# First half of the queries projected ahead of the keys, with the loads in that order and LoRA's B handled late

## The edit

TensorE projects the first half of the queries first (with the first piece of Wq in two loads of 512 KB), then the keys; the load queue takes the two Wq pieces ahead of Wk, which becomes one load, and LoRA's B goes behind the last piece of Wq. VectorE rotates and turns these queries ahead of the keys. ScalarE copies the turned keys to group 1 alone, VectorE to group 3. The values' part ahead of the scores shrinks from two slices to one. GpSimd divides the first exponentials before it splits LoRA's B. The queries' and keys' results lie in other banks, and the second half of the values waits for the products of the queries' second rotation. ScalarE rounds the last 256 columns of the context's second batch alone; before, VectorE took 128 of them.

```diff
--- before.py
+++ after.py
@@ -55,7 +55,6 @@
 QUARTER = HALF // 2
 
 CTX_LAST = [slice(0, HALF), slice(HALF, HALF + QUARTER), slice(HALF + QUARTER, E)]
-LAST_SPLIT = E - P
 OUT_PIECES = [(0, HALF // 2), (HALF // 2, HALF), (HALF + HALF // 2, HALF // 2)]
 A_COLS = 2 * LORA_R
 WO_PIECES = [(0, 2 * P), (2 * P, 4 * P), (6 * P, 2 * P)]
@@ -173,7 +172,7 @@
         XT = [None, [bank[0], bank[1]], [bank[2], bank[3], bank[4]]]
         MTP = bank[6]
         XP = [bank[0], bank[1]]
-        QP, KP, VP = [bank[6], bank[7]], bank[7], [bank[1], bank[0]]
+        QP, KP, VP = [bank[7], bank[0]], bank[6], [bank[1], bank[0]]
         SCO = [bank[2], bank[3], bank[4], bank[5]]
         score_banks = banks[:, 2 * HALF:6 * HALF].rearrange("p (b h n) -> p b h n", b=B, h=2)
         PTP = [[bank[6], bank[6]], [bank[2], bank[4]]]
@@ -187,7 +186,8 @@
         s_cst, s_x = sem("ident_ready"), sem("x_params_ident_and_mask_loaded")
         s_ctx = [sem(f"ctx{c}_loaded") for c in range(KT - 1 + len(CTX_LAST))]
         s_wq = [sem(f"wq{c}_loaded") for c in range(4)]
-        s_wk, s_wv = [sem(f"wk{c}_loaded") for c in range(2)], sem("wv_loaded")
+        s_wq0 = [sem(f"wq0_half{c}_loaded") for c in range(2)]
+        s_wk, s_wv = sem("wk_loaded"), sem("wv_loaded")
         s_wo = [sem(f"wo{c}_loaded") for c in range(4)]
         s_qw, s_scl, s_bia = sem("qw_loaded"), sem("scales_loaded"), sem("bias_loaded")
         s_aT, s_bT = sem("aT_loaded"), sem("bT_loaded")
@@ -228,7 +228,8 @@
         s_rp = sem("rotation_products")
         s_rk = sem("rotated")
         s_qT = sem("qT_ready")
-        s_kTo, s_kTp = sem("keys_of_own_group_turned"), sem("keys_of_group_ahead_copied")
+        s_kTo = sem("keys_of_own_group_turned")
+        s_kTp, s_kTd = sem("keys_of_group_0_copied"), sem("keys_of_group_2_copied")
         s_z = sem("masked_exponentials_zeroed")
         s_pe = sem("even_probabilities_ready")
         s_s = sem("scores_done")
@@ -312,21 +313,23 @@
             for j, cols in enumerate(CTX_LAST):
                 c0, c1 = B * cols.start, B * cols.stop
                 sp.dma_start(last_words[:, c0:c1], ctx_last[:, c0:c1]).then_inc(s_ctx[KT - 1 + j], 16)
-            for c in range(2):
-                ks = slice(4 * c, 4 * c + 4)
-                sp.dma_start(wk[:, ks, :], wk_in[:, ks, :]).then_inc(s_wk[c], 16)
-
             for c in range(4):
                 h, kk = divmod(c, 2)
                 ks = slice(4 * kk, 4 * kk + 4)
+                if c == 0:
+                    for part in range(2):
+                        two = slice(2 * part, 2 * part + 2)
+                        sp.dma_start(wq[:, h, two, :], wq_in[c, :, two]).then_inc(s_wq0[part], 16)
+                    continue
                 sp.dma_start(wq[:, h, ks, :], wq_in[c]).then_inc(s_wq[c], 16)
-                if c == 0:
-                    sp.dma_start(bTs[:, :], bT).then_inc(s_bT, 16)
+                if c == 1:
+                    sp.dma_start(wk[:, :, :], wk_in).then_inc(s_wk, 16)
                 if c == 2:
                     sp.dma_start(wv[:, :, :], wv_in).then_inc(s_wv, 16)
+            sp.dma_start(bTs[:, :], bT).then_inc(s_bT, 16)
             sp.dma_start(aTs[:, :, :], aT.rearrange("p (k n) -> p k n", k=KT)).then_inc(s_aT, 16)
 
-            sp.wait_ge(s_u8, B * (KT - 1) + 4)
+            sp.wait_ge(s_u8, B * (KT - 1) + 3)
             sp.wait_ge(s_u8a, 5)
             for c in range(4):
                 sp.dma_start(wo[:, 2 * c:2 * c + 2, :], wo_in[c]).then_inc(s_wo[c], 16)
@@ -384,7 +387,7 @@
             act.wait_ge(s_ctx[KT], 16)
             quantise_second(KT - 1, CTX_LAST[1])
             act.wait_ge(s_ctx[KT + 1], 16)
-            quantise_second(KT - 1, slice(CTX_LAST[2].start, LAST_SPLIT))
+            quantise_second(KT - 1, CTX_LAST[2])
             for j, done in enumerate((1, 3)):
                 act.wait_ge(s_nt, done)
                 nc.scalar.activation(x1T[:, 4 * j:4 * j + 4, :], XT[1][j][:, :], ACT.Copy).then_inc(s_x1T, 1)
@@ -392,9 +395,7 @@
             deviation(1)
             nc.scalar.activation(warm[:, :], warm[:, :], ACT.Exp).then_inc(s_warm, 1)
             act.wait_ge(s_kTo, 1)
-            for g in (1, 3):
-                nc.scalar.activation(kT[g * TG:(g + 1) * TG, 0, :], kT[(g - 1) * TG:g * TG, 1, :],
-                                     ACT.Copy).then_inc(s_kTp, 1)
+            nc.scalar.activation(kT[TG:2 * TG, 0, :], kT[0:TG, 1, :], ACT.Copy).then_inc(s_kTp, 1)
 
             def exponent(a, h):
                 act.wait_ge(s_sub, 2 * a + 2 - h)
@@ -468,6 +469,14 @@
             pool.wait_ge(s_xp, len(LAST_PIECES))
             for a in range(A):
                 nc.gpsimd.memset(eS[:, a, :, 0, :, TG:2 * TG], 0.0).then_inc(s_z, 1)
+            def divide_even(a):
+
+                e4 = of_parity(eS, 0, a)
+                pool.wait_ge(s_inv, 2 * a + 2)
+                nc.gpsimd.tensor_tensor(e4, e4, rinv[:, a, 0].unsqueeze(3).to_broadcast([P, B, R, TG]),
+                                        ALU.mult).then_inc(s_pe, 1)
+
+            divide_even(0)
             pool.wait_ge(s_bT, 16)
             nc.gpsimd.tensor_copy(bF[:, :], bTs[:, :]).then_inc(s_bh, 1)
             pool.wait_ge(s_bh, 1)
@@ -475,14 +484,6 @@
                 rows = slice(q * P // 4, (q + 1) * P // 4)
                 nc.gpsimd.tensor_tensor(bF[rows, :], bTs[rows, :], bF[rows, :], ALU.subtract).then_inc(s_bF, 1)
             pool.wait_ge(s_bF, 2)
-            def divide_even(a):
-
-                e4 = of_parity(eS, 0, a)
-                pool.wait_ge(s_inv, 2 * a + 2)
-                nc.gpsimd.tensor_tensor(e4, e4, rinv[:, a, 0].unsqueeze(3).to_broadcast([P, B, R, TG]),
-                                        ALU.mult).then_inc(s_pe, 1)
-
-            divide_even(0)
             pool.wait_ge(s_rk, 3)
             pool.wait_ge(s_aT, 16)
             nc.gpsimd.tensor_copy(aF[:, :, 0:LORA_R], aTs[:, :, :]).then_inc(s_aF, 1)
@@ -604,7 +605,6 @@
             for j, cols in enumerate(CTX_LAST):
                 dve.wait_ge(s_ctx[KT - 1 + j], 16)
                 quantise(0, KT - 1, cols)
-            quantise(1, KT - 1, slice(LAST_SPLIT, E))
 
             dve.wait_ge(s_x0r, 1)
             for j, cols in enumerate(LAST_PIECES):
@@ -635,19 +635,23 @@
                 nc.vector.tensor_tensor(dst, dst, tmp, ALU.add).then_inc(s_rk, 1)
 
             dve.wait_ge(s_tab, 1)
-            dve.wait_ge(s_k, 1)
-            rotate(0, KP[:, 0:2 * P], kr[:, :], rot[:, HALF:HALF + 2 * P], 8)
-            dve.wait_ge(s_rk, 1)
-            nc.vector.transpose(kT[:, 1, :], kr[:, :]).then_inc(s_kTo, 1)
-
             def turn_queries(a):
-                dve.wait_ge(s_rk, a + 2)
+                dve.wait_ge(s_rk, 2 * a + 1)
                 nc.vector.transpose(qT[:, a].rearrange("p r q -> p (r q)"),
                                     qr[:, a * HALF:(a + 1) * HALF]).then_inc(s_qT, 1)
 
+            def copy_keys(g):
+                nc.vector.tensor_copy(kT[g * TG:(g + 1) * TG, 0, :], kT[(g - 1) * TG:g * TG, 1, :]).then_inc(s_kTd, 1)
+
             dve.wait_ge(s_q, 1)
-            rotate(1, QP[0][:, :], qr[:, 0:HALF], rot[:, 0:HALF], 16)
+            rotate(0, QP[0][:, :], qr[:, 0:HALF], rot[:, 0:HALF], 16)
             turn_queries(0)
+            dve.wait_ge(s_k, 1)
+            rotate(1, KP[:, 0:2 * P], kr[:, :], rot[:, HALF:HALF + 2 * P], 8)
+            dve.wait_ge(s_rk, 2)
+            nc.vector.transpose(kT[:, 1, :], kr[:, :]).then_inc(s_kTo, 1)
+            dve.wait_ge(s_kTo, 1)
+            copy_keys(3)
 
             def row_sum(k):
 
@@ -806,7 +810,7 @@
                 cross(KT - 2, j, cols.start, cols.stop)
             for j, cols in enumerate(LAST_PIECES):
                 for q in range(2):
-                    pe.wait_ge(s_u8, B * (KT - 1) + (1, 1, 2, 4)[2 * j + q])
+                    pe.wait_ge(s_u8, B * (KT - 1) + (1, 1, 2, 3)[2 * j + q])
                     pe.wait_ge(s_u8a, 2 + 2 * j + q)
                     c0 = cols.start + q * QUARTER
                     last = cross(KT - 1, j, c0, c0 + QUARTER)
@@ -915,32 +919,34 @@
             spread_sums(1)
             transpose_x1(1)
 
-            pe.wait_ge(s_wk[0], 16)
-            for j, (k, n) in enumerate(PIECES[0:2]):
-                pe.wait_ge(s_nT, j + 1)
-                project(KP[:, 0:2 * P], lambda k: wk[:, k, :], k, k + n)
-            pe.wait_ge(s_wk[1], 16)
+            pe.wait_ge(s_wq0[0], 16)
+            pe.wait_ge(s_nT, 1)
+            queries(0, 0, 1)
+            pe.wait_ge(s_nT, 2)
+            queries(0, 1, 2)
+            pe.wait_ge(s_wq0[1], 16)
+            queries(0, 2, 4)
+            pe.wait_ge(s_wq[1], 16)
             pe.wait_ge(s_nT, 3)
-            project(KP[:, 0:2 * P], lambda k: wk[:, k, :], 4, KT).then_inc(s_k, 1)
-            pe.wait_ge(s_wq[0], 16)
-            queries(0, 0, 4)
-            pe.wait_ge(s_wq[1], 16)
             queries(0, 4, KT).then_inc(s_q, 1)
-            pe.wait_ge(s_rk, 1)
+            pe.wait_ge(s_wk, 16)
```

(9 more changed lines are left out.)

## What the kernel has to compute

```python
x = x + matmul(fake_quant(layernorm(x)), fake_quant(ctx))          # 128 tokens x 1024
n = layernorm(x)
q, k, v = n @ Wq.T, n @ Wk.T, n @ Wv.T                              # 1024, 256 and 256 columns
q, k = q * cos + rotate_half(q) * sin, k * cos + rotate_half(k) * sin
x = x + softmax(causal(q @ k.T) / sqrt(32)) @ v @ Wo.T
n = layernorm(x)
x = x + n @ (qweight * scales).T + bias + 2 * (n @ lora_A.T) @ lora_B.T
```

## The kernel as it stood

| what | value |
|---|---|
| median of 3 runs | 82.69 us (82.56 to 82.92) |
| the profiled execution | 82.95 us, span in the trace 81.2 us |
| TensorE busy (matmuls) | 69.4 us, 85% of the span |
| VectorE, ScalarE, GpSimd busy | 54.6, 29.3 and 24.9 us |
| granted TensorE clock | full in all 40 slices |
| chain that ended last | TensorE 63%, DMA 23% |
| moved by DMA | 22.78 MB, mean 281 GB/s |

### One profiled run, no edit

The page is one execution under the profiler, slowest core; times in us unless marked ns, Lnnn a source line. Parts: engine busy times, 40 slices in busy tenths (PEclk is TensorE's granted clock), DMA queues, the critical chain, the costliest instruction groups (busy, mean ns, idle before and its releaser), DMA issues.

```text
span 81.2 us, 1310 instructions
## 1 busy us (share of the span) xinstructions
PE 69.4 (85%) x504; PEld 42.5 (52%) x505; DVE 54.6 (67%) x117; ACT 29.3 (36%) x55; POOL 24.9 (31%) x21
## 2 busy tenths in 40 slices
PE   0019659999798899999999999999999999999940
PEld 0003143543246685434464489645858547978830
DVE  4488999997589665400858986099990618757870
ACT  6101245000283783400001977539659404450000
POOL 7991029930002000899000033000899200000000
PEclk9999999999999999999999999999999999999999
DMA  1999999999999999999999999997100000000132
GB/s 33 360 424 416 428 424 420 436 424 428 394 376 321 452 400 424 424 424 436 394 407 416 412 412 402 359 380 296 38 0 0 0 0 0 0 8 0 41 126 92
DMA packets 5734, 22.78 MB, mean 281 GB/s; under 512 B 480, under 2 KB 1888, under 8 KB 4192
## 3 DMA queue, kind: packets, MB, share of 16 engines
q1 hardware_dynamic: 5728, 22.70, 70.3%
HBM read 22.17 MB, written 0.52 MB: 280 GB/s over the span
## 4 chain that ended last, share of the span: by engine, by line
PE 63%; DMA 23%; SPq 6%; DVE 3%; issue 1%; ACT 1%; DVEq 0%
PE bank L833 27%; DMA raw<-ctx_last_dram 23%; PE bank L897 18%; PE bank L977 10%; SPq L311 4%; PE bank L867 2%; PE bank L854 2%; PE bank L879 1%; PE bank L907 1%; SPq L314 1%; DVE x L612 1%; PE bank L820 1%; DVE ctxq L584 1%; ACT turned L390 1%; DVE ctxq L730 1%
## 5 line engine op out<-in xcount | busy, mean ns | idle before, releaser
L897 PE MATMUL bank<-raw,turned 128*128 128x512 f32 (+2 forms) x48 | 15.0, 455 | 0.0
L833 PE MATMUL bank<-wq,nT 128*128 128x512 f32 x32 | 14.5, 602 | 0.0
L584 DVE TENSOR_SCALAR ctxq<-raw,sc,x_row 128x1024 uint8<-128x1024 f32 (+3 forms) x18 | 13.3, 789 | 1.8 <-DMA raw<-ctx_dram 1.4
L897 PEld LDWEIGHTS bank<-raw,turned 128*128 128x128 f32 x48 | 8.6, 190 | 4.5 <-issue 3.8
L793 PE MATMUL bank<-ctxq,shift_parts 128*64 128x512 f16 (+1 forms) x72 | 10.2, 370 | 0.5 <-DVE ctxq L584 0.5
L833 PEld LDWEIGHTS bank<-wq,nT 128*128 128x128 f32 x32 | 5.8, 190 | 7.4 <-issue 6.2
L763 PE MATMUL bank<-warmb 128*128 128x512 bf16 x9 | 4.2, 599 | 6.0 <-DVE stats L553 5.8
L467 POOL TENSOR_SCALAR x0r<-x_row,rowsum 128x1024 f32<-128x1024 f32 x1 | 5.1, 5132 | 5.3 <-DVE rowsum L597 5.3
L793 PE MATMUL bank<-ctxq,q1T 128*64 128x512 f16 (+1 forms) x36 | 6.5, 355 | 0.0
L793 PEld LDWEIGHTS bank<-ctxq,shift_parts 128*64 128x64 f16 x72 | 3.5, 111 | 5.3 <-DVE ctxq L584 1.7
L401 ACT ACTIVATE ctxq<-ctxq 128x512 f32<-128x512 f32 (+1 forms) x4 | 2.1, 523 | 11.6 <-DVE ctxq L663 11.6
(11 more groups left out here) (114 smaller groups left out, 110.5 us busy)
## 6 DMA issues: line engine op xcount, KB each, us to landing
raw<-ctx_dram SPq DMA_DIRECT2D x7, 1024.0 KB, 11.6
wq<-wq_dram SPq DMA_DIRECT2D x4, 1024.0 KB, 21.4
raw<-wo_dram SPq DMA_DIRECT2D x4, 1024.0 KB, 21.4
wk<-wk_dram SPq DMA_DIRECT2D x2, 512.0 KB, 19.8
wv<-wv_dram SPq DMA_DIRECT2D x1, 1024.0 KB, 23.3
raw<-qwT_dram SPq DMA_DIRECT2D x1, 1024.0 KB, 19.4
x_row<-x_dram SPq DMA_DIRECT2D x1, 594.0 KB, 3.6
raw<-ctx_last_dram SPq DMA_DIRECT2D x1, 512.0 KB, 18.3
```

What stands on the lines that cost most here:

```text
L584: nc.vector.tensor_scalar(to[:, cols], ctx_words(b, k, cols), sc[:, 1:2], par[:, Z2:Z2 + 1], ALU.mult, ALU.add).then_inc(s_u8, 1)
L833: last = nc.tensor.matmul(dst, nT[:, k, :], weight(k), start=(k == 0), stop=(k == KT - 1))
L897: last = nc.tensor.matmul(WOP[j][:, 0:n], cT[:, k, :], wo_row[:, k, row0:row0 + n], start=(k == 0), stop=(k == KT - 1))
```

## Expected

TensorE was taken as the bound from 27.83 us: 0.6 us of standing still, less 0.15 of waiting that stays and 0.1 for ScalarE's rounding, gives about 0.35 us gained. Predicted 82.3 us, range 81.7 to 82.9.

## On the chip

About level: a run takes 0.23% less time than it did.

The changed kernel takes 82.57 us (median of 22 runs, 82.42 to 83.05) against 82.78 us for the kernel before (22 runs, 82.56 to 83.13): a ratio of 0.9977, 95% interval 0.9968 to 0.9985. That is 0.21 us faster, a quarter of a per cent. The larger sample puts the kernel before 0.09 us above the median of three that stood at the start. Two runs among those of the experiments, 97.83 us of the kernel before and 84.45 us of a variant, stand well above all others of the same kernel and are left out of the ratios.

A forecast was written before the change was run, and what follows sets the result against it.

The forecast's parts named there:

- the waits for the load stream: TensorE, before the change: 0.13 us lost for the first query weight, 0.28 us for the next piece of Wq.
- a wait of 0.2 us ahead of the scores: TensorE's query and value passes, about 6.5 us, take 6.72 up to the scores; the some 0.2 lost goes, or nearly.
- a cost of 0.1 us for the longer rounding on ScalarE: ScalarE's last rounding gets longer in the changed kernel, which may cost 0.1 us.
- only standing still can be won: From 27.83 us TensorE's matmuls run almost without a break to the end; only time it stands still can be won.
- the keys' weights come in time: In the changed load stream they should land near 34 us, before they are wanted at 34.9; the 0.28 us goes.
- LoRA's work is off the path: LoRA's B on GpSimd lies off the path in both its old and its new place.
- the wait for the second megabyte stays: Queries need Wq's second megabyte at 31.27 us; it should land near 31.4, so some 0.15 us of waiting stays.
- This reading of the prediction: At Wq's next piece TensorE lost 0.28 us, not the weight loader's 0.85 idle, as the loader runs ahead.

## Afterwards

### Why the prediction was wrong in its size

The direction held, and so did the waits for the load stream as the main thing to win; the forecast gain of about 0.35 us, to 82.3 us, was too large. The kernel went from 82.78 to 82.57 us, by 0.21 us. The step that failed is a wait of 0.2 us ahead of the scores, which the new order was to win: it was worth about 0.03 us. Two other terms were off and nearly cancel: 0.24 us of waiting stayed in the profiled execution where 0.15 was put, and a cost of 0.1 us for the longer rounding on ScalarE did not show. The waits were also read from one long execution, so that even the right terms promised more than the typical execution held.

**The main cause.** LoRA's B, 0.52 MB, no longer stands in the load stream ahead of the second piece of Wq, which TensorE waited for. With B loaded and split late alone, and keys still ahead of queries, the kernel took 82.61 us, ratio 0.9979 (0.9964 to 0.9994); the whole change gives 0.9977 (0.9968 to 0.9985). With the split late alone and the load where it was, it took 82.77 us, ratio 0.9995 (0.9983 to 1.0007). The order of queries and keys adds nothing that these times show: with it and B ahead of the keys' weights the kernel took 82.89 us (ratio 1.0014), with B ahead of Wq's second piece 83.91 us (1.0134). From the first projection's weight load to that of the scores, the profiled executions of these five and of the kernel before took 13.53 to 13.58 us plus the time that TensorE stood still for loads (0.22 us is added where two value matmuls run behind the scores and not before): 0.45 us before, 0.16 with the split late alone, none with B loaded and split late, 0.24 in the changed kernel, 0.39 and 1.66 with B put back in these two places.

**Right: only standing still can be won.** After 27.7 us the end follows TensorE's list. In these six profiled executions the time was 41.11 to 41.14 us longer than the moment at which the scores start, with the same 0.22 us added, so a wait saved ahead of them arrives at the end in full.

**Right: the keys' weights come in time, and LoRA's work is off the path.** The first key weights were loaded at 34.46 us, on the beat of the matmuls. Moving the split on GpSimd alone gave 82.77 against 82.80 us. The longer last rounding on ScalarE, allowed 0.1 us, cost nothing that can be seen: the projections began 3.34 us after VectorE took up the last context piece before (24.46 to 27.80), and 3.32 us after (24.36 to 27.68). Nor did it win anything: VectorE, with one piece to round where it had two, waited 0.22 us for TensorE's last context matmuls before it could go on. The first row is from the kernel before, the others from the changed one (start us, us, instruction, from the timelines):

```profile
24.46 0.67 DVE L584 TENSOR_SCALAR ctxq<-raw,sc,x_row 128x256 uint8<-128x256 f32 x2 [0.27 <-DMA raw<-ctx_last_dram]
...
24.36 0.42 DVE L585 TENSOR_SCALAR ctxq<-raw,sc,x_row 128x256 uint8<-128x256 f32 x1 [0.26 <-DMA raw<-ctx_last_dram]
24.99 0.75 DVE L612 SCALAR_TENSOR_TENSOR x<-bank,sc,x0r 128x512 f32<-128x512 f32 x1 [0.22 <-PE bank L797]
```

**Wrong: a wait of 0.2 us ahead of the scores.** From the landing of Wq's second piece to the scores 6.72 us went by before, against about 6.5 us of matmuls. The prediction had taken the 0.2 us between as lost to waiting, and let the change win it. Some 0.1 us of it is the load of the first weights (35.15, first matmul near 35.25). The rest is the weight loader's idle time before the scores' first load, put down to "issue", which means to nothing the profile shows: 0.15 us before, and 0.15 us in both kernels that kept the old order. These are rows of the timeline before and, last, of its chain (start us, us, instruction):

```profile
41.00 0.71 DVE L645 STREAM_TRANSPOSE turned<-ctxq 128x512 f32<-128x512 f32 x1
41.83 0.80 PEld L854 LDWEIGHTS bank<-kT,turned 32*64 32x64 f32 x64 [0.15 <-issue]
...
27.39 0.30 DVE nT L525
```

In the changed kernel the copied keys lay ready at 40.75 us, 0.48 us before the scores' first load, and the turned queries earlier still; the gap is 41.23 - (40.92 + 0.19) = 0.12 us all the same. So the term of 0.2 was worth about 0.03. Where that 0.03 comes from is not shown, but the old order had no slack here: the turned queries were finished at 41.71 us, 0.12 ahead of the scores' load, and TensorE's first key weights followed VectorE's nT by as little (27.69 to 27.80, 0.11 us). What takes the rest of the gap is not shown either; it stands where the weights change from 128 by 128 to 32 by 64.

**Wrong in size: the waits were read from one execution, a long one.** The profiled execution of before took 82.95 us, 0.17 above the median of 82.78. Its waits for Wq's two pieces were 0.17 us for the first (keys done near 31.36, query matmul at 31.96 - 0.43 = 31.53) and 0.28 for the second (34.11 + 0.86 = 34.97 to 35.68 - 0.43 = 35.25):

```profile
31.96 0.19 PEld L833 LDWEIGHTS bank<-wq,nT 128*128 128x128 f32 x1 [0.24 <-issue]
...
34.11 0.19 PEld L833 LDWEIGHTS bank<-wq,nT 128*128 128x128 f32 x1 [0.24 <-issue]
35.15 0.30 PEld L833 LDWEIGHTS bank<-wq,nT 128*128 128x128 f32 x2 [0.85 <-DMA wq<-wq_dram]
35.68 0.19 PEld L833 LDWEIGHTS bank<-wq,nT 128*128 128x128 f32 x1 [0.24 <-issue]
```

The kernel with only the split moved, whose loads are the same, began its projections at the same 27.80 us, lost nothing for the first piece and 0.16 us for the second, and took 82.63 us: 0.29 us less waiting, 0.32 us less time. An execution of before at the median then lost about 0.45 - 0.17 = 0.28 us, as an estimate from these rows; it holds if the projections begin at 27.80 there too, and in the six profiled executions they began between 27.68 and 27.90. The starting point of 82.69 us, a median of three, lay 0.09 us too low on top of that.

**About right: the wait for the second megabyte stays.** It was put at 0.15 us. It was 0.24 us in the changed kernel's profile, and about 0.1 us (30.43 + 0.86 = 31.29 to 31.81 - 0.43 = 31.38) in the kernel whose loads differ only behind that piece, with B ahead of the keys' weights. What can be won is thus, by the estimate above, 0.28 us and the 0.03 of the order, less the 0.1 to 0.24 that stays: about 0.1 to 0.2 us. The measured 0.21 lies at its upper end.

**How the idle time had to be read.** The page calls the weight loader idle for 0.85 us ahead of the second piece of Wq, but TensorE lost 0.28. The loader runs one matmul ahead, so its idle time holds most of a matmul that is still running. Over the six loads of this kind behind a matmul of 512 columns, in five executions, the idle time shown (0.66 to 2.22 us) was 0.56 to 0.57 us more than TensorE stood still (0.09 to 1.66 us). The Trainium skill, page "TensorE: Matmul & The Clock Gate", section "Architectural detail: the array is 16× 32×32, not 1× 128×128", says that TensorE's queue can pull weight loads ahead of matmuls in flight. The trace agrees: in the changed kernel the keys' first weights load at 34.46 and their first matmul starts at 34.89. This reading of the prediction held.

What stays open is whether the other pieces (the first piece of Wq in two loads, the copy of keys on VectorE, ScalarE's longer last rounding) do anything to the time. They were not tried one by one; together with the order of projections they lie within the 0.04 us between 82.57 and 82.61, which the intervals don't separate.

### What to carry to other kernels

When one stream feeds an engine that never otherwise rests, look first for bytes that stand ahead of a piece it waits for and are wanted much later: here moving 0.52 MB, and GpSimd's work on it, gave 82.61 us where the whole change gave 82.57. The reordering of compute shifted which tensor sat in the late place of the stream: TensorE stood for Wq's second megabyte at another moment. Waits of a few tenths of a microsecond should be read from several executions before they are summed. And a gap that names no DMA and no other engine as releaser should not be counted as a wait before something shows that it is one: here 0.15 us of such a gap went to 0.12.

### What the runs showed of the hardware

The moment at which the same piece lands differs between executions, here by 0.29 us at the least: with the loads unchanged, Wq's first weights were loaded at 31.43 us, released by the DMA, in one execution, and at 31.14 us without a DMA wait in another. The Trainium skill, page "DMA: Bandwidth & Descriptors", section "Why a DMA increments its semaphore by 16 and not by 1", says that up to 16 engines work on a DMA and finish independently, and that only the full count means that all data has landed. No run here shows single engines, so whether the spread of the landings comes from there stays open.

The granted TensorE clock fell for two slices, about 12 to 16 us, in the profiled execution of the changed kernel: the page shows 6 and 5 tenths of full speed there, so most of that stretch was at the lower level, 1.2 GHz. The slices just ahead of it show TensorE 5 and 6 tenths busy, but those of the kernel before show 6 and 5, and its clock stayed full. The kernel with only the GpSimd split moved had the same dip (mean 0.979 of full speed in both executions). The times show no cost: the six of the 22 runs of the changed kernel with a mean below 0.98 have a median of 82.57 us, the other sixteen 82.59 us.
